# Layer 0 of a four-layer image network: depthwise windows as 8x8 blocks, odd patches copied in SBUF, halves interleaved

## Chip, cores and metric

One Trainium2 chip, 8 cores, one image for each core and no exchange between them. The metric is device time in microseconds of the slowest core. All data are float32.

## The reference

An image x of 32 channels by 128 x 128 pixels goes through four residual layers, x = x + layer(group_norm(x)), with one group for each channel. Layers 1 to 3 are 3x3 convolutions with gates and norms and aren't changed. Layer 0 is:

```python
q = conv2d(conv2d(x, q_w, 0), q_dw, 1, groups=c)
kv = conv2d(conv2d(x, kv_w, 0), kv_dw, 3, groups=2 * c)
k, v = (kv[:, :c], kv[:, c:])
qp = patchify(q, PATCH)
kp = patchify(k, PATCH)
of = jnp.fft.fft2(qp) * jnp.fft.fft2(kp)
out = jnp.fft.ifft2(of).real.astype(x.dtype)
out = unpatchify(out)
mu = out.mean(axis=1, keepdims=True)
var = ((out - mu) ** 2).mean(axis=1, keepdims=True)
out = (out - mu) / jnp.sqrt(var + 1e-05) * ln_w[None, :, None, None] + ln_b[None, :, None, None]
out = out * v
out = conv2d(out, proj_w, 0) + proj_b[None, :, None, None]
```

PATCH is 8; q_w, kv_w and proj_w are 1x1 convolutions; q_dw is depthwise 3x3 and kv_dw depthwise 7x7.

## The kernel before

**Layout.** The 128 partitions are 4 bands of 32 image rows times 32 channels. A band holds 4 rows of 16 patches. The upper half (half 0) is the first two patch rows of each band, the lower half (half 1) the other two; a half has 128 patches. Layer 0 goes through four parts (half, cc), where cc is the half of the 16 + 16 channels: (0,0), (0,1), (1,0), (1,1).

**Windows.** The raw image with 3 rows of halo comes in by DMA, and three engines write its normalized pixels as overlapping strips (kvs, 14 columns wide for each patch; qs, 10 wide), the cut_kv and cut_q functions. A product on TensorE with a piece of such a strip as the weights (8 rows x 14 = 112 pixels, or 6 x 14 = 84) and wkv as the moving 128 columns (L482) is the 1x1 convolution and a transpose at once: pixels stand on the partitions, and k and v of 16 channels for 4 bands along the free side. A window job is 4 such products into one of four PSUM banks, evicted by ScalarE (L824). The halves have 3 and 2 pieces, so parts have 12, 12, 8 and 8 kv jobs; (0,0) and (1,0) have 8 q jobs besides (L490), whose windows serve all channels.

**Depthwise steps.** Each part has four steps (patch_conv, L499). A step multiplies, channel by channel, the windows with tables that hold the 7x7 filter and, for k, the Fourier transform of a patch (L523, k and v beside each other on two column halves of TensorE, two products in sequence for the two pieces of a window), and then the q windows with the q table (L534). A step fills banks 4 + 5 or 6 + 7. ScalarE evicts k three times (L837) and v twice (L842); VectorE multiplies with q in four operations (product, L1088). The step with 4 channels has 128 patches; those of part (1,1) have 8 channels and 64 patches. Step n waits until step n - 2 is evicted. The tables are made on TensorE at the start (make_tq, make_tk) from loaded Toeplitz forms.

**Norm and projection.** For each of 4 banks of a half: inverse transform (L541), center on VectorE (sum L1098, subtraction L1100), squares on ScalarE (L854), variance (L1104), root (L858), reciprocal (L1110), product with v, already gated on GpSimd (L1439), and 1/deviation (L1113), and the sum with the bias times v (L1116 on VectorE, L1444 on GpSimd). GpSimd has applied ln_w and ln_b to v before (affine, L1431 and L1432). Then 4 transposes for each bank (L572), an eviction (L865), 16 projection products (L592). Upper half: VectorE adds to x (L1122) and takes statistics (L1125). Lower half: TensorE adds x first (add_x, L584) and VectorE takes statistics from PSUM (L1130). After all 8 banks the group norm of layer 1 follows, and its first convolution (L618).

**Order.** Every engine has its own instruction list, written by hand, with semaphores between them: nothing is reordered at run time. The raw image's place is loaded again, in another row order, by one 2 MB DMA on SyncE's queue when the strips of both halves are cut; VectorE adds proj_b to it (L1203). The weights of later layers (late) are loaded at the start to a place of their own, late constants and experts after the last depthwise step (L408, L409). TensorE's order after the tables:

```python
for n in range(len(JOBS[1, 0])):
    window_job(1, 0, n)
    if n == 2:
        inverse_early()
for b in range(LB):
    transposes(0, b)
for step in range(STEPS):
    patch_conv(1, 0, step)
    project(0, step)
```

Before this stand part (0,0)'s windows and steps, then part (0,1)'s; behind it part (1,1)'s, 5 jobs, 2 steps, 3 jobs, two inverses, 2 steps (L666 to L687).

## Time and profile before

| What | us |
|---|---|
| median of 3 runs | 341.15 (340.86 to 341.5) |
| profiled execution | 342.38 |
| its span, slowest core (7) | 340.4 |
| spans of the 8 cores | 336.1 to 340.4 |
| TensorE busy | 314.0 (92%) |
| VectorE busy | 224.7 (66%) |
| ScalarE busy | 158.1 (46%) |
| GpSimd busy | 124.7 (37%) |
| mean granted TensorE clock, core 7 | 0.975 |

The busy shares are means over the whole span. TensorE's busy time counts pipelined products from their start to a modelled end. The profiled execution is one run of its own, with the profiler on; all rows below are of it and of core 7. In the rows, PE is TensorE, PEld its weight loads, DVE VectorE, ACT ScalarE, POOL GpSimd, SP SyncE. A float32 product of TensorE that keeps its weights of 64 to 128 columns stands as two records.

### The profile page before, as it was taken

Reading aid. Unit: us, or ns where it says so; the run is one execution under the profiler, and the core shown is the slowest. Engines: PE = TensorE matmul, PEld = TensorE weight load, DVE = VectorE, ACT = ScalarE, POOL = GpSimd, SP = SyncE. Lnnn points to the kernel's source line nnn. Section 1 sums busy time; section 2 is a strip of 40 time slices with the busy share of each in tenths; the row PEclk is TensorE's granted clock in tenths of the full one; section 3 lists DMA queues with packets and bytes.
Section 4 is the critical chain, followed back from the end, with each engine's and each line's share of the span. In section 5 each row is a group of like instructions: output and inputs, shape, how many; then the busy total and the mean of one; then the engine's idle time right before and its main releaser. Section 6 shows DMA issues by size and latency. Waiting matters only on the chain.

```text
span 340.4 us, 8449 instructions; the slowest of 8 cores (336.1 to 340.4 us)
## 1 busy us (share of the span) xinstructions
PE 314.0 (92%) x3638; PEld 197.9 (58%) x3638; DVE 224.7 (66%) x432; ACT 158.1 (46%) x279; POOL 124.7 (37%) x165
## 2 busy tenths in 40 slices
PE   8499999988989997789999999997997799999996
PEld 3399999975978986467773333244432234533343
DVE  2731525078988648968536618998999897871455
ACT  1345279697749777349342043200865200386200
POOL 1340255035403335949320043320833475473100
PEclk9789999999999999979999999999999699999999
DMA  7999000006000004100000000000000000000033
GB/s 200 304 258 232 7 2 4 0 2 248 1 2 2 2 4 131 34 0 5 2 4 2 0 2 0 1 2 0 2 2 0 2 0 3 0 2 2 2 123 125
DMA packets 3270, 14.57 MB, mean 43 GB/s; under 512 B 382, under 2 KB 894, under 8 KB 2590
## 3 DMA queue, kind: packets, MB, share of 16 engines
q1 hardware_dynamic: 3186, 13.91, 13.8%
q8 instruction: 29, 0.48, 0.6%
q0 software_dynamic: 48, 0.13, 0.1%
q14 instruction: 7, 0.06, 0.1%
HBM read 11.94 MB, written 2.10 MB: 41 GB/s over the span
## 4 chain that ended last, share of the span: by engine, by line
PE 58%; DVE 24%; ACT 8%; issue 4%; DMA 3%; POOL 1%; SPq 1%; DVEq 0%; POOLq 0%
PE ps L603 25%; PE ps L482 8%; PE ps L618 6%; PE ps L523 5%; ACT arena L837 4%; DMA arena<-q_toeplitz 3%; DVE arena L1309 3%; DVE arena L1062 3%; DVE arena L1113 2%; PE ps L490 2%; PE ps L459 2%; PE ps L445 2%; DVE arena L1277 2%; DVE arena L1271 1%; DVE arena L1316 1%
## 5 line engine op out<-in xcount | busy, mean ns | idle before, releaser
L603 PE MATMUL ps<-arena,late 128*32 128x512 f32 (+3 forms) x840 | 86.4, 568 | 0.5 <-ACT arena L952 0.4
L603 PEld LDWEIGHTS ps<-arena,late 128*32 128x32 f32 x840 | 32.7, 110 | 52.5 <-issue 49.8
L1088 DVE TENSOR_TENSOR arena<-ps,arena 64x256 f32<-64x256 f32 x64 | 27.0, 423 | 28.2 <-ACT arena L837 27.7
L603 PE MATMUL ps<-arena,l3w 128*32 128x512 f32 (+3 forms) x432 | 41.7, 546 | 0.3 <-DVE arena L1062 0.3
L824 ACT ACTIVATE arena<-ps 112x512 f32<-112x512 f32 (+2 forms) x56 | 31.9, 595 | 19.2 <-PE ps L482 9.6
L819 ACT ACTIVATE arena<-xs,small 128x512 f32<-128x512 f32 (+2 forms) x27 | 18.1, 755 | 45.0 <-DVE small L1052 45.0
L482 PE MATMUL ps<-data,arena 128*112 128x128 f32 (+1 forms) x320 | 36.3, 274 | 0.2 <-DVE arena L1151 0.2
L482 PEld LDWEIGHTS ps<-data,arena 128*112 128x112 f32 (+1 forms) x320 | 35.2, 172 | 1.7 <-issue 1.6
L1407 POOL COPY arena<-arena 64x512 f32<-64x512 f32 x24 | 20.6, 860 | 38.2 <-DVE arena L1316 15.8
L523 PE MATMUL ps<-arena,tk 112*64 112x128 f32 (+3 forms) x320 | 31.6, 253 | 2.0 <-ACT arena L842 1.9
L603 PEld LDWEIGHTS ps<-arena,l3w 128*32 128x32 f32 x432 | 17.9, 108 | 24.4 <-issue 23.3
L837 ACT ACTIVATE arena<-ps 32x512 f32<-32x512 f32 (+1 forms) x48 | 28.2, 588 | 8.3 <-PE ps L523 7.3
L523 PE MATMUL ps<-arena,tv 112*64 112x128 f32 (+3 forms) x320 | 31.7, 253 | 0.0
L523 PEld LDWEIGHTS ps<-arena,tk 112*64 112x64 f32 (+1 forms) x320 | 28.7, 136 | 4.6 <-issue 2.3
L1431 POOL TENSOR_TENSOR arena<-arena,data 128x256 f32<-128x256 f32 x16 | 11.7, 729 | 49.1 <-ACT arena L842 49.1
L523 PEld LDWEIGHTS ps<-arena,tv 112*64 112x64 f32 (+1 forms) x320 | 28.7, 136 | 0.0
L1402 POOL TENSOR_SCALAR arena<-xs,small 64x512 f32<-64x512 f32 (+2 forms) x27 | 22.8, 853 | 0.9 <-DVE small L1052 0.9
L1062 DVE TENSOR_SCALAR arena<-xs,small 64x512 f32<-64x512 f32 (+2 forms) x27 | 21.4, 863 | 0.1
L618 PE MATMUL ps<-arena,late 128*32 128x192 f32 (+4 forms) x432 | 20.5, 352 | 0.3 <-DVE arena L1062 0.3
L618 PEld LDWEIGHTS ps<-arena,late 128*32 128x32 f32 x432 | 15.4, 111 | 5.8 <-issue 1.1
L1067 DVE COPY arena<-arena 64x512 f32<-64x512 f32 x24 | 10.6, 441 | 12.3 <-ACT arena L985 11.7
L424 PE MATMUL ps<-tk 128*128 128x512 f32 x30 | 17.1, 703 | 1.5 <-DVE tk L1153 1.5
(140 smaller groups left out, 484.7 us busy)
## 6 DMA issues: line engine op xcount, KB each, us to landing
xs<-x_rows SPq DMA_DIRECT2D x1, 2048.0 KB, 8.0
arena<-k_toeplitz SPq DMA_DIRECT2D x1, 1568.0 KB, 17.5
xs<-x_bands SPq DMA_DIRECT2D x3, 512.0 KB, 6.5
out<-xs SPq DMA_DIRECT2D x3, 512.0 KB, 2.8
late<-late_weights SPq DMA_DIRECT2D x1, 1376.0 KB, 26.9
tv<-v_table SPq DMA_DIRECT2D x1, 896.0 KB
arena<-experts SPq DMA_DIRECT2D x1, 720.0 KB, 6.9
tv<-v_table SPq DMA_DIRECT2D x1, 672.0 KB
```

Of the source, the lines that this page charges most:

```text
L424: nc.tensor.matmul(ps[:, bank, :], rows[:, 0:P], rows[:, 0:BANK], start=True, stop=True)
L482: last = nc.tensor.matmul(ps[0:m, job % WINDOW_BANKS, :].rearrange("p (c j g) -> p c j g", j=WJ, g=BLK)[:, :, j, :], kvs[:, WJ * wg + j, y ...
L523: last = nc.tensor.matmul(ps[NF * v:NF * (v + 1), b, c:BANK:nch], t[0:MKV[h], h, ch0 + c, :], kvt[0:MKV[h], s0:s1 + 1:s1 - s0, v, ch0 - CC ...
L603: last = nc.tensor.matmul(ps[C * r:C * (r + 1), n if bank is None else bank, W * q.start:W * q.stop], w[:, r, dx, :], buf[:, q0 + q.start: ...
L618: last = nc.tensor.matmul(o, w[:, r, dx, :], eighths(buf[:, q0 + q.start:q0 + q.stop, x0:x0 + W])[:, :, :, s0:s1], start=(dx == 0), stop=( ...
L819: nc.scalar.activation(nin[0][:, q0:q1, LEFT:LEFT + W], xq[:, q0:q1, :], ACT.Identity, bias=nmr, scale=rstd).then_inc(nin_a, 1)
L824: nc.scalar.activation(to, bank, ACT.Copy).then_inc(win_ev, 1)
L837: last = nc.scalar.activation(spec[to:to + p1 - p0, :, sub, ch0:ch0 + nch], bank[p0:p1], ACT.Copy)
L1062: nc.vector.tensor_scalar(nin[1][64:P, q0 + 1:q1 + 1, LEFT:LEFT + W], xq[64:P, q0:q1, :], rstd[64:P, :], nmr[64:P, :], ALU.mult, ALU.add). ...
L1088: last = nc.vector.tensor_tensor(part, bank[NF * s:NF * (s + 1)], part, ALU.mult)
L1402: nc.gpsimd.tensor_scalar(nin[1][0:64, q0:q1, LEFT:LEFT + W], xq[0:64, q0:q1, :], rstd[0:64, :], nmr[0:64, :], ALU.mult, ALU.add).then_inc ...
L1407: nc.gpsimd.tensor_copy(inner(hid[1], n, 0, 0, 64), inner(hid[0], n, 0, 0, 64)).then_inc(hid_l, 1)
```

## The change

Windows are made from disjoint 8x8 blocks instead of overlapping strips. The 5 x 17 blocks of a band (xn, with an 18th column of zeros) begin 3 pixels above and left of the patches, so a patch's 14x14 window lies in 2 x 2 blocks. A product now has two neighbouring blocks, 128 pixels, as its weights. That gives the windows of even patches; those of odd patches are the same numbers on other partitions: the upper 64 partitions move down and the lower 64 of the next pair move up. SyncE makes them with two SBUF to SBUF copies for each piece and part. A kv job is 4 products as before but covers 8 blocks; an extra side job for each part makes the last pair (3 or 2 products, as many small evictions).

All 16 steps now have 8 channels and 64 patches, even or odd ones. Order of the half-1 steps: even patches of both channel halves, then odd ones. The k and v tables grow to 128 rows. Jobs of (0,1) and (1,0) stand between the eight steps of the upper half; those of (1,1) in banks 4 to 7 after the inverse. The lower half has its own places for v and z. The image is loaded again in 8 parts, each behind a step, and GpSimd adds proj_b. Late weights move into the arena and load after the last step. The core of the diff:

```diff
+def window_jobs(half, cc):
+    kv = [(KV, i, mg) for mg in range(2) for i in NEW_PIECES[half]]
+    kv.insert(len(NEW_PIECES[half]), (SIDE, NEW_PIECES[half], None))
+    return kv + [(Q, row, wg) for wg in range(NQP // NWP) for row in range(2)] if cc == 0 else kv
+STEP_ORDER = [(0, cc, step) for cc in range(2) for step in range(STEPS)]
+STEP_ORDER += [(1, cc, 2 * odd + step) for odd in range(2) for cc in range(2) for step in range(2)]
+BETWEEN = spread(FIRST_JOB[0, 1], END_JOB[0, 1], STEPS) + spread(FIRST_JOB[1, 0], END_JOB[1, 0], STEPS)
...
+            def odd_windows(part):
+                for i in NEW_PIECES[part[0]]:
+                    even, odd = (kvt_flat[:, slot(i, part[1]), e] for e in range(2))
+                    sp.wait_ge(win_ev, piece_jobs(part, i))
+                    sp.dma_start(odd[0:NF], even[NF:P]).then_inc(odd_land[part], 16)
+                    sp.dma_start(odd[NF:P, 0:C * NE - BLK], even[0:NF, BLK:]).then_inc(odd_land[part], 16)
+            def x_rows(n):
+                sp.wait_ge(kv_full, n + 1)
+                sp.dma_start(flat(n), rows_in[:, BANK * n:BANK * (n + 1)]).then_inc(x_land[n], 16)
+            odd_windows((0, 0))
+            sp.wait_ge(xn_dve, 2)
+            sp.wait_ge(xn_act, 2)
+            sp.wait_ge(qs_edge, 2)
+            for n in range(STEPS - 1):
+                x_rows(n)
+            odd_windows((0, 1))
+            for n in range(STEPS - 1, CH):
+                x_rows(n)
+            odd_windows((1, 0))
+            odd_windows((1, 1))
             sp.wait_ge(kv_full, 4 * STEPS)
+            sp.dma_start(region(LATE + N_LATE_CONST, N_LATE_DATA), late_data_in).then_inc(late_land, 16)
...
+                if odd:
+                    pe.wait_ge(odd_land[part], 32 * len(NEW_PIECES[half]))
+                    if half == 1:
+                        pe.wait_ge(odd_land[0, cc], 32 * len(NEW_PIECES[0]))
+                else:
+                    pe.wait_ge(win_ev, FIRST_JOB[part] + N_KV[part])
+                if half == 1:
+                    pe.wait_ge(win_ev, N_JOBS)
...
             def transposes(half, b):
                 if half == 0:
+                    pe.wait_ge(z_dve, 2 * (b // 2) + 2)
                 else:
+                    pe.wait_ge(z_pool, LB - 1)
+                    if b >= 2:
+                        pe.wait_ge(z_dve, LB + 1)
                 for j in range(JB):
+                    patch = NEO * (j % 2) + BLK * (JB // 2 * b + j // 2)
...
+            windows(0, END_JOB[0, 0])
+            make_tk()
             pe.wait_ge(vtab_land, 32)
             pe.wait_ge(tk_ev, TK)
+            for n in range(2 * STEPS):
+                patch_conv(n)
+                windows(*BETWEEN[n])
+            inverse_early()
+            windows(FIRST_JOB[1, 1], N_JOBS)
+            for n in range(2 * STEPS, 3 * STEPS - 1):
+                patch_conv(n)
+            for bs in ((0, 1), (2, 3)):
+                for b in bs:
+                    transposes(0, b)
+                patch_conv(3 * STEPS - 1 + bs[0])
+                for b in bs:
+                    project(0, b)
+                patch_conv(3 * STEPS + bs[0])
             for b in range(2):
                 inverse_late(b)
+            patch_conv(4 * STEPS - 1)
```

ScalarE, after the upper half's steps and jobs:

```diff
+            squares(0, 0)
+            windows(FIRST_JOB[1, 1], FIRST_JOB[1, 1] + 2)
+            squares(0, 1)
+            deviations(0, 0)
+            windows(FIRST_JOB[1, 1] + 2, N_JOBS)
+            squares(0, 2)
+            deviations(0, 1)
+            patch_conv(2 * STEPS)
+            squares(0, 3)
+            deviations(0, 2)
+            patch_conv(2 * STEPS + 1)
+            deviations(0, 3)
+            patch_conv(2 * STEPS + 2)
+            for bs in ((0, 1), (2, 3)):
+                for b in bs:
+                    transposed(0, b)
+                patch_conv(3 * STEPS - 1 + bs[0])
+                patch_conv(3 * STEPS + bs[0])
             for b in range(2):
                 squares(1, b)
+            patch_conv(4 * STEPS - 1)
```

VectorE, after center(0, 0) and center(0, 1):

```diff
             for b in range(LB):
                 variance(0, b)
                 if b + 2 < LB:
                     center(0, b + 2)
                 scale(0, b)
+                if b >= 1:
+                    product(2 * STEPS + b - 1)
+            product(3 * STEPS - 1)
             dve.wait_ge(x_biased, CH)
+            add_projection(0)
+            add_projection(1)
+            product(3 * STEPS)
+            product(3 * STEPS + 1)
+            add_projection(2)
+            add_projection(3)
+            product(3 * STEPS + 2)
             for b in range(2):
                 center(1, b)
+            product(3 * STEPS + 3)
             for b in range(2):
                 variance(1, b)
+            for b in range(2):
+                scale(1, b)
```

GpSimd, from the second q cut on:

```diff
+            affine(0)
+            for n in range(1, 2 * STEPS - 1):
+                affine(n)
+                bias_x(n - 1)
+            affine(2 * STEPS - 1)
             for b in range(LB):
                 gate(0, b)
+            for n in range(2 * STEPS, 3 * STEPS):
+                affine(n)
+            for n in range(CH - 2, CH):
+                bias_x(n)
+            for n in range(3 * STEPS, 4 * STEPS - 1):
+                affine(n)
             gate(1, 0)
             gate(1, 1)
+            affine(4 * STEPS - 1)
             add_bias(0)
             add_bias(1)
```

## Rows read from the trace of the kernel before

**Rows 1.** The chain of waits, layer 0: start us, us, what ran.
```profile
21.18 10.48 PE ps L482 x96
...
38.65 6.99 PE ps L490 x64
45.63 1.92 PE ps L523 x32
...
54.92 0.44 PE ps L534 x8
...
80.97 1.10 PE ps L541 x4
...
118.11 2.01 PE ps L523 x64
120.12 0.47 PE ps L534 x16
120.59 1.87 PE ps L523 x64
...
153.86 20.52 PE ps L618 x394
```
**Rows 2.** Groups by shape, 0 to 150 us: count, busy us, mean ns, idle before.
```profile
L482 PE MATMUL ps<-data,arena 128*112 128x128 f32 x256 | 29.8, 274 | 0.2 <-DVE arena L1151 0.2
...
L824 ACT ACTIVATE arena<-ps 112x512 f32<-112x512 f32 x32 | 18.7, 598 | 9.3 <-PE ps L482 9.0
...
L1431 POOL TENSOR_TENSOR arena<-arena,data 128x256 f32<-128x256 f32 x16 | 11.7, 729 | 49.1 <-ACT arena L842 49.1
...
L482 PE MATMUL ps<-data,arena 128*84 128x128 f32 x64 | 8.4, 275 | 0.0
...
L1203 DVE TENSOR_SCALAR xs<-xs,data 128x512 f32<-128x512 f32 x8 | 3.3, 481 | 0.0
```
**Rows 3.** Timeline of ScalarE, one depthwise step's eviction: start us, us.
```profile
75.59 1.80 ACT L837 ACTIVATE arena<-ps 64x512 f32<-64x512 f32 x3
77.41 0.78 ACT L842 ACTIVATE arena<-ps 64x256 f32<-64x256 f32 x2
```
**Rows 4.** Timeline of VectorE, scale products, the last product, center, last statistics.
```profile
86.95 1.77 DVE L1113 TENSOR_TENSOR arena<-arena,small 128x512 f32<-128x512 f32 x1
...
95.32 0.69 DVE L1113 TENSOR_TENSOR arena<-arena,small 128x512 f32<-128x512 f32 x1
...
135.04 0.86 DVE L1088 TENSOR_TENSOR arena<-ps,arena 64x256 f32<-64x256 f32 x2 [0.15 <-ACT arena L837]
...
137.14 0.69 DVE L1098 TENSOR_REDUCE small<-ps 128x16 f32<-128x512 f32 x1
...
150.04 0.70 DVE L1130 BATCH_NORM_STATS2 small<-ps 128x6 f32<-128x512 f32 x1 [0.94 <-PE ps L592]
```
**Rows 5.** Timeline of TensorE, transposes and projections of the lower half.
```profile
140.81 1.95 PE L592 MATMUL ps<-arena,data 128*32 128x128 f32 x64
144.53 0.66 PE L572 MATMUL ps<-const,arena 128*128 128x128 f32 x4 [1.77 <-POOL arena L1444]
...
146.40 3.56 PE L592 MATMUL ps<-arena,data 128*32 128x128 f32 x64
```
**Rows 6.** Windows: length, busy us of PE, PEld, DVE, ACT, POOL; PEclk; DMA share, GB/s.
```profile
16.00:20.00 4.00, 4.00 (x20) 4.00 (x20) 2.20 (x4) 2.57 (x3) 4.00 (x3) 0.50 1.02 333
...
144.00:146.00 2.00, 0.85 (x6) 0.61 (x7) 1.97 (x3) 0.60 (x1) 0.48 (x1) 1.00 0.00 0
146.00:148.00 2.00, 2.00 (x36) 1.70 (x39) 0.96 (x2) 1.50 (x3) 1.47 (x11) 0.58 0.00 0
```
**Rows 7.** The same view with image and expert loads, and SyncE's timeline.
```profile
80.00:81.00 1.00, 0.16 (x4) 0.03 (x2) 0.86 (x2) 0.94 (x4) 0.11 (x1) 1.00 0.96 410
136.00:137.00 1.00, 1.00 (x6) 0.43 (x8) 0.96 (x2) 0.00 (x0) 1.00 (x2) 1.00 1.01 207
...
76.28 0.35 SPq L405 DMA_DIRECT2D xs<-x_rows  x1
```

More of the change, by code:

```diff
@@ L46 @@
 JP = W // PATCH
+NJB = JP + 2
 NPAT = 2 * JP * BLK
@@ L493, in window_job @@
-                last.then_inc(win_full, 1)
-            def windows(half, cc):
-                for n in range(len(JOBS[half, cc])):
-                    window_job(half, cc, n)
-            def patch_conv(half, cc, step):
-                end = FIRST_JOB[half, cc] + len(JOBS[half, cc])
-                n = step_number(half, cc, step)
-                ch0, nch, sub = step_part(half, cc, step)
-                b = 4 + step % 2 * 2
+                    y0 = PATCH * patch_row(half, i)
+                    for m in range(WJ):
+                        j = 2 * (WJ * (group % 2) + m) + group // 2
+                        last = nc.tensor.matmul(bank[0:MQ].rearrange("p (c j g) -> p c j g", j=WJ, g=BLK)[:, :, m, :],
+                                                qs[:, j, y0:y0 + WINQ, :].rearrange("p y x -> p (y x)"), wq, start=True, stop=True)
@@ L505, in patch_conv, with windows @@
+                last.then_inc(win_full, 1)
+            def windows(first, end):
+                for n in range(first, end):
+                    window_job(n)
+            def patch_conv(n):
+                half, cc, step = STEP_ORDER[n]
+                part = half, cc
+                ch0, sub = step_part(cc, step)
+                odd = step // 2
+                b = 4 + n % 2 * 2
                 if n >= 2:
@@ L834, in patch_conv, with windows @@
+            def windows(first, end):
+                for n in range(first, end):
+                    window_job(n)
+            def patch_conv(n):
+                half, cc, step = STEP_ORDER[n]
+                ch0, sub = step_part(cc, step)
+                bank = ps[:, 4 + n % 2 * 2, :].rearrange("p (q n c) -> p q n c", c=NCH, q=2)
                 act.wait_ge(kv_full, n + 1)
                 for p0, p1, to in ((0, NF, 0), (NRE, NF, NF), (0, NRE, NF + NRE)):
-                    last = nc.scalar.activation(spec[to:to + p1 - p0, :, sub, ch0:ch0 + nch], bank[p0:p1], ACT.Copy)
+                    last = nc.scalar.activation(spec[to:to + p1 - p0, :, sub, ch0:ch0 + NCH], bank[p0:p1], ACT.Copy)
@@ new lines, in _ @@
+            windows(0, END_JOB[0, 0])
+            for n in range(2 * STEPS):
+                patch_conv(n)
+                windows(*BETWEEN[n])
+            squares(0, 0)
[9 more added lines that the diff above has]
+            patch_conv(2 * STEPS + 1)
@@ L924, in _ @@
[L924 to L929 removed]
             for b in range(2, LB):
+                squares(1, b)
+            for b in range(2, LB):
+                deviations(1, b)
+            for b in range(LB):
                 transposed(1, b)
```

510 lines of the change are left out of this document (217 added, 293 removed).

## The prediction

> **What bounds the kernel now.** I read the chain of waits first. Up to 154 us it is layer 0, the only part that the change touches; from there on it should run as before. The chain [rows 1] falls into five stretches. From 21.2 to 45.6 TensorE alone sets the pace: 12 window jobs, the k table, 8 q jobs. From 45.6 to 81.0 come eight depthwise steps with the 12 window jobs of the second channel half between them. From 81.0 to 99.5 VectorE's layer norm of the upper half sets the pace and TensorE makes the lower half's windows beside it. From 99.5 to 137.1 come steps, projections and more window jobs. From 137.1 to 153.9 come the rest of the second norm and the projection.
>
> The groups by shape [rows 2] give the prices. A kv window job is 4 products of 0.218 us (10.48 us for 48 products), a q job 0.87 (6.99 for 8), and ScalarE takes 0.60 to evict one; one affine operation of GpSimd takes 0.73, a pair 1.5, and VectorE's eight bias additions 3.3 together. The ScalarE timeline [rows 3] has a step's eviction: three copies of 0.60 and two of 0.385, 2.6 with the gaps. On TensorE a step with 128 patches takes 1.9 + 0.44; one with twice the channels and 64 patches takes 2.01 + 0.47 and then 1.87 + 0.47 [rows 1]. So the new form of all 16 steps costs nothing: 2.4 each before and after.
>
> **Removed and added.** Kv products fall from 160 to 90 (27 for each part of the upper half, 18 for the lower), evictions of a whole bank from 56 to 36, with 10 small ones for the side blocks, taken at 0.30 each, for 128 columns, between nothing and the 0.385 of 256 columns [rows 3]. The weights of a product become 128 columns. With 84 and with 112 columns a record took the same, 275 and 274 ns [rows 2], so I take 0.218 and, as the other end, a pitch grown with the columns, 0.218 x 128/112 = 0.25; over 90 products that is 2.8 us, of which the 27 of stretch 1 (0.9) lie openly on the path. Less than 0.218 is excluded, since the 128 moving columns stay.
>
> **1. To the first step.** 27 products in place of 48 are 4.6 us off. The k table now comes last, so its last eviction (0.69) is no longer hidden under q jobs, and with its wait is 0.8 of loss. First step at 41.8 instead of 45.6. The image is cut into 8x8 blocks by three engines before 21.2, about as many elements as now; the lower blocks go to GpSimd behind its q cut, done by about 22 and first read after 61. The k and v tables grow by 480 KB each, but 1376 KB of late weights leave the early loads, so no table is later.
>
> **2. Steps 0 to 7.** TensorE: 8 x 2.4, 7 jobs of the second channel half (5.9), and 13 of the lower half (18 x 0.218 + 6.99 = 10.9), 36.0 in sum. ScalarE has 8 x 2.62 + 4.5 + 8.1 = 33.6 in the same queue order. One place stalls: step 4 needs the last kv job evicted, and that stands behind step 3's eviction and another job, 1.75 us of TensorE. Inverse at 41.8 + 37.8 = 79.65, against 80.97. So interleaving buys only 1.3 us here, but the 14 us of lower-half windows now lie ahead of the norm. GpSimd gets the 8 bias additions, no faster there (I take 0.6 to 0.86 each, from VectorE's 0.41 and the 0.73 of an affine operation scaled); the first six have room between affine pairs, one pair in each period of 3.4 us or more. SyncE's first row load waits for the second q cut, which GpSimd ends near 48 as now.
>
> **3. Norm of the upper half, steps 8 to 15.** Laid beside each other by hand, queue by queue. Inverses run from 79.65 to 83.5. TensorE's last 5 jobs (3.9) end at 87.45; ScalarE, with squares and roots between them, has evicted them at 88.55, and only then may step 8 start, since its wait names all window jobs: in PSUM at 90.5, evicted at 93.1. VectorE has centers of 1.33 from 80.75 on, variances of 0.65 and scales of 1.7 (0.27 + 0.70 + 0.70); a scale product beside a GpSimd gate takes 1.77 instead of 0.69 [rows 4], and I let one of four collide. Banks 0 and 1 are done at 93.0, product 8 at 94.75, variance 2 at 95.4. ScalarE has root 2 in its queue ahead of step 9, which has been in PSUM since 92.9, and so evicts it only by 98.3; the same once more with root 3 (variance 3 at 99.7), so step 10 is evicted at 102.6. TensorE may run two steps ahead of the evictions and no more. ScalarE copies two transposes and then evicts step 11 by 106.4. GpSimd's affine pair of step 11 ends at 107.9, and bias additions 6 and 7 stand behind it: VectorE, free since 106.5, may add no projection before 109.1. From there VectorE is full: 4 additions with statistics (1.34 each), products 12 to 14 (1.75 each), two centers, to 122.5. ScalarE's second square follows, then step 15's eviction from 123.1, and the last product ends at 125.8 against 135.9 [rows 4]: 10.1 ahead, 8.8 more than at the inverse and the largest gain.
>
> **4. Back from it.** Before, one scale (1.24) stood between the last product and the center of bank 2; now two variances (1.3), two scale products with their reciprocals, one of them beside a GpSimd sum (2.4), do: 3.7. That center starts at 129.5 against 137.1: 7.6 ahead.
>
> **5. The tail.** Each transpose now mixes patches of the even and the odd banks, so even the first waits for the third biased bank. Before, two of four banks were transposed and projected by 142.8 [rows 5]. After center 2, that third bank takes 6.25 us (135.75). Then TensorE does four transposes of 0.65, one addition of x of 1.0 and four projections of 0.98 in a row, with waits for two buffers: 8.3 us to the last statistics at full clock. But the clock: TensorE idled 1.8 us before a short transpose and again behind it, and in the next 2 us the granted clock was 0.58 where it had been 1.00, so mostly the lower of its two levels, 1.2 and not 2.4 GHz; 64 records of projection took 3.56 us where 64 had taken 1.95 [rows 5, 6]. Now TensorE idles 7 us. I take half clock for the first 4 to 5 us, as at the start [rows 6], and 10.65 us: statistics end at 146.4, and with the 3.1 from there [rows 1, 4] the convolution starts at 149.5 instead of 153.86.
>
> **The copies.** SyncE issues 20 copies of 64 partitions by 4.6 KB (295 KB), 8 row loads for one, and the late load; an issue took 0.35 with the queue free [rows 7]. Those of the first part (upper half, first channels) are needed at 49, those of the lower half at 105, more than 10 us after their jobs. The tight ones are those of the second part, (0,1): the last job is evicted at 59.1 and step 6 wants them at 68.7. The nearest row is the 64-partition load of the experts: 207 GB/s at full DMA share, where the 128-partition image had 410 [rows 7]. Four copies are then 5.7 us, landed by about 66.5, 2.2 before need; so they cost nothing, and as they are added work they can gain nothing. At 410 they would land near 63.7, which is the other end. The Trainium skill (SBUF - State Buffer, section on Door 1, the DMA port swizzle) says that partitions 0 to 63 reach only 8 of 16 ports and so half the rate; by that rule the trace agrees, 207 against 410. The late weights start near 119.6, with 2.7 MB behind them; at these rates they land by 132, 17 before need. The row loads 3 to 7 stand behind the copies in the queue; GpSimd's additions that use them have several us.
>
> **The sum.** 3.8 off, 2.5 given back in stretch 2, 8.8 off, 2.5 given back, 3.3 given back: 4.3 us. The profiled execution took 342.38 us (span 340.4), so 338.1; the median of the runs is 1.2 lower, so **336.8**. A measurement of this kernel tells about 0.2% (0.7 us) from no change.
>
> **Rivals.**
> A, a full clock in the tail. For it: from 144 to 146 the clock was still 1.00 though TensorE was busy for 0.85 of 2 us [rows 6]. Against: 7 us idle. 2.2 us better: 334.6. Chance 0.18.
> B, half clock through the whole tail. Four transposes (1.15), x (2.0), four projections (1.78) with their waits end 3.8 us later: 340.6, no real change. For it: the two transposes of rows 5 didn't keep the clock up. Chance 0.15. The Trainium skill (TensorE: Matmul & The Clock Gate, Part 4: PE-mode transpose) says that transposes don't count as busy for the clock; by that rule the tail, which starts with them, would be this case.
> C, slower: the copies. If SBUF to SBUF goes at a third of the load's rate, about 70 GB/s, since both ends are now SBUF, the last of (0,1) lands near 77.5 and step 6, behind which all of TensorE's queue stands, starts 8.8 us late: 345.6. Up to 2.2 us of lateness is free; below 94 GB/s it eats the whole gain. Nothing in the trace moves SBUF to SBUF, which speaks for it as much as against it; against it speaks that the loads, which have only one end in SBUF, already halve with half the partitions, so that it is that end and not the source that limits them. Chance 0.12.
> The forecast has 0.55; its own range is 335.0 to 338.8: 0.9 and up to 1.1 us for wider weights above, and below and above a collision more or less on VectorE (1.1 each).
>
> The range takes in A with 1 us of error below, B and the milder half of C above: 333.5 to 341.9. Faster by over 0.2%: forecast, A and a third of B, 0.78; same: the middle of B, 0.07; slower: the rest of B and C, 0.15.
>
> **What would show it.** Right: first step near 41.8; first inverse near 79.7; odd copies landed before step 6; VectorE waiting for x_biased near 107; last product near 126; transposes of the lower half all after one GpSimd addition, with a clock of 0.5 in the records; convolution near 149.5. Wrong: TensorE waiting for a DMA before step 2, 6 or 12, a step of 64 patches over 2.5 us, or an unchanged tail. A gap before the convolution that waits for the late load would also be a miss.

## The result and the profile after

| What | before | after |
|---|---|---|
| median of the runs beside each other, us | 341.39 (340.86 to 341.93) | 340.04 (339.64 to 340.25) |
| ratio, 95% interval | | 0.996 (0.9946 to 0.9975) |
| profiled execution, slowest span, us | 342.38, 340.4 | 339.64, 337.9 |
| TensorE, ScalarE, GpSimd busy, us | 314.0, 158.1, 124.7 | 304.0, 143.9, 137.8 |
| DMA, MB | 14.57 | 21.48 |

The change is faster by 1.35 us; 4.3 were forecast. The direction was right and the size was not, and the direction was luck: the 4.3 us were to come out of layer 0, which gained nothing, and what was gained came from elsewhere, as shown below.

The slowest core of the profiled execution is now core 6. First its chain of waits in layer 0, which answers to [rows 1]; start, duration, what ran:

```profile
24.53 2.68 PE ps L557 x24
27.21 6.99 PE ps L568 x64
34.20 7.15 PE ps L532 x64
41.34 0.83 issue
42.17 2.09 PE ps L597 x64
44.26 0.47 PE ps L607 x16
44.73 1.09 PE ps L557 x8
...
59.19 1.09 ACT arena L890 x2
60.42 2.08 PE ps L597 x64
...
82.17 3.58 PE ps L615 x16
```

L557 is the kv window job, L568 the q job, L532 the k table, L597 and L607 the step, L615 the inverse. The first step starts at 42.17, 0.4 later than forecast. Then read the gap between the rows: a step is 2.5 us, one window job between two steps 1.09, and ahead of step 4 (60.42) the chain leaves TensorE and goes to ScalarE's eviction of window banks. The inverse comes at 82.17 and not at 79.65; before it was at 80.97.

Groups by shape, 0 to 150 us, answering to [rows 2]:

```profile
L1501 POOL TENSOR_SCALAR xs<-xs,data 128x512 f32<-128x512 f32 x8 | 12.5, 1562 | 1.4 <-DMA xs<-x_rows 1.4
L890 ACT ACTIVATE arena<-ps 128x512 f32<-128x512 f32 x20 | 11.5, 598 | 9.4 <-PE ps L557 9.2
...
L1182 DVE TENSOR_TENSOR xs<-ps,xs 128x512 f32<-128x512 f32 x4 | 2.7, 682 | 4.4 <-POOL xs L1501 4.4
...
L894 ACT ACTIVATE arena<-ps 128x128 f32<-128x128 f32 x10 | 2.1, 279 | 0.1
```

The first line is the surprise: a bias addition on GpSimd takes 1.56 us, and the third shows who pays, VectorE, 4.4 us ahead of its first projection addition. Its timeline, answering to [rows 4], with the last product, the center of bank 2 and the last statistics:

```profile
108.01 0.86 DVE L1147 TENSOR_TENSOR arena<-ps,arena 64x256 f32<-64x256 f32 x2 [0.28 <-ACT arena L912]
113.29 0.69 DVE L1182 TENSOR_TENSOR xs<-ps,xs 128x512 f32<-128x512 f32 x1 [4.42 <-POOL xs L1501]
...
129.06 0.86 DVE L1147 TENSOR_TENSOR arena<-ps,arena 64x256 f32<-64x256 f32 x2 [0.28 <-ACT arena L912]
...
134.07 0.68 DVE L1157 TENSOR_REDUCE small<-ps 128x16 f32<-128x512 f32 x1
...
150.42 0.70 DVE L1190 BATCH_NORM_STATS2 small<-ps 128x6 f32<-128x512 f32 x1 [0.18 <-PE ps L666]
```

TensorE's timeline of the tail, answering to [rows 5]:

```profile
140.43 1.12 PE L645 MATMUL ps<-const,arena 128*128 128x128 f32 x4 [6.11 <-POOL arena L1496]
141.34 1.91 PE L658 MATMUL ps<-xs,const 128*128 128x512 f32 x2
143.05 1.06 PE L645 MATMUL ps<-const,arena 128*128 128x128 f32 x4
144.04 3.08 PE L666 MATMUL ps<-zt,data 128*32 128x128 f32 x64
```

and the windows, answering to [rows 6]; the column behind the five engines is the granted clock:

```profile
106.00:108.00 2.00, 2.00 (x40) 1.90 (x43) 0.84 (x2) 1.94 (x4) 0.59 (x1) 0.50 0.00 0
108.00:110.00 2.00, 2.00 (x58) 1.75 (x49) 0.85 (x2) 0.76 (x2) 1.15 (x2) 0.78 0.03 8
...
142.00:146.00 4.00, 4.00 (x46) 2.70 (x48) 0.00 (x0) 0.78 (x2) 0.00 (x0) 0.50 0.00 0
146.00:148.00 2.00, 2.00 (x40) 1.68 (x32) 1.40 (x2) 0.25 (x1) 0.00 (x0) 0.90 0.00 0
```

TensorE idles 6.1 us and then works its tail at 0.50, its lower level of 1.2 GHz, up to 146. This was forecast; the same low clock from 106 on, after idling 2.5 us, was not, nor a third one ahead of it: on all 16 cores of two profiles of this kernel the clock is also low between 124 and 136, where TensorE waits 4.4 us for the last product, and on 6 of the 16 near 104 to 110.

**Where did 1.35 us come from?** One core of one execution is a weak witness, since the cores reach the same instruction up to 3 us apart. So I took, on all eight cores, the start of four instructions: the first center (L1157, before L1098), the first projection addition (L1182, L1122), the last statistics (L1190, L1130), and layer 1's first convolution (L692, L618). Means over the cores, with the lowest and highest convolution, in us from the start of each core's span, for every profile of this study:

```
kernel (profiles)         center   addition  statistics  convolution
before (3)                81.9     104.6     149.7       153.5 (152.2 to 154.8)
after (2)                 82.8     112.9     149.7       153.5 (152.4 to 155.1)
e1_bias_early             82.5     108.2     146.3       150.1 (148.8 to 151.6)
e2_bias_two_ops           82.7     111.1     147.2       151.0 (149.7 to 152.0)
e3_warm_tail              82.5     112.6     147.0       150.9 (149.9 to 151.6)
e4_blocks                 88.8     118.9     154.8       158.6 (156.9 to 160.1)
c7_early_warm             82.9     108.6     145.3       149.2 (147.2 to 151.7)
c8_early_warm_two         82.7     108.3     144.7       148.6 (146.7 to 151.0)
d9_front_load             83.3     113.4     149.8       153.7 (152.8 to 155.1)
d10_copies_twice          90.7     120.7     157.1       160.9 (159.4 to 161.9)
d11_bias_vector           82.6     112.5     149.3       153.2 (152.1 to 154.7)
d12_all_warm_twice        82.4     108.1     143.5       147.3 (146.5 to 148.1)
f15 (d12 once more)       83.0     108.7     144.9       148.7 (146.5 to 151.0)
f13_none_after_3          81.5     111.6     147.9       151.7 (150.0 to 152.9)
f14_all_and_f13           80.9     106.6     143.0       146.9 (146.1 to 147.9)
```

By the first two lines layer 0, the only part whose instructions changed, gains nothing: 153.5 both times, where single profiles of before have 153.1, 153.6 and 153.9. Its first center even comes 0.9 us later than before. The addition comes later in the new order because more steps stand ahead of it, so its rows compare only among the kernels of the new order. The 1.35 us lie behind the convolution, in code that the change does not touch. Every core of these five profiles drops to the low clock once in layers 2 and 3, at one of two places. Windows of before, core 7 (the slowest), then core 0 (of the quick ones):

```profile
234.00:244.00 10.00, 7.59 (x81) 3.62 (x83) 8.67 (x17) 5.83 (x9) 6.32 (x8) 1.00 0.01 2
264.00:274.00 10.00, 8.26 (x54) 2.31 (x50) 8.60 (x17) 1.83 (x4) 5.27 (x6) 0.66 0.01 2
```

```profile
234.00:244.00 10.00, 7.60 (x69) 3.48 (x71) 8.67 (x17) 5.88 (x9) 6.37 (x8) 0.83 0.01 2
264.00:274.00 10.00, 8.27 (x82) 3.21 (x82) 8.05 (x19) 1.20 (x2) 6.77 (x8) 1.00 0.01 2
```

On core 0 it falls between 234 and 244, where TensorE is busy for 7.6 of 10 us, and convolution to end takes 183.0 us; on core 7 between 264 and 274, ahead of the long convolutions, and it takes 186.5. Over the profiles: of 24 cores of before, 12 have it at the late place (184.5 to 186.5 us from convolution to end) and 12 at the early one (182.9 to 184.1). Of 16 cores of after all 16 have it at the early one (183.0 to 184.1). The time is that of the slowest core, and the slowest spans were 340.4, 338.3 and 339.3 before and 337.9 and 338.4 after, 1.2 us apart on the mean: that is the measured gain. The spans of the executions that the ratios rest on say the same: 338.5 us or more on 67 of 304 cores of before and on 1 of 128 of after.

In some executions cores of a die show a lower clock from about 240 us to their end, which costs them 15 us or more; layer 0 is over by then, so the experiments are read by the table above first, and a ratio is given only where executions free of it on every core were timed.

### The profile page after: what moved, and what is told of

Its sections match the earlier page's. It is cut to its first block, busy times and chain, and to the rows that moved or that the text cites. A ratio compares the mean times of both kernels' runs of the same rounds, so it can differ in the third digit from the quotient of the medians.

```text
span 337.9 us, 9148 instructions; the slowest of 8 cores (335.9 to 337.9 us)
## 1 busy us (share of the span) xinstructions
PE 304.0 (90%) x3978; PEld 190.3 (56%) x3978; DVE 219.6 (65%) x418; ACT 143.9 (43%) x264; POOL 137.8 (41%) x181
## 2 busy tenths in 40 slices
DMA packets 5943, 21.48 MB, mean 64 GB/s; under 512 B 816, under 2 KB 1328, under 8 KB 5328
## 4 chain that ended last, share of the span: by engine, by line
PE 58%; DVE 25%; ACT 5%; issue 5%; DMA 3%; POOL 2%; SPq 1%; DVEq 0%; POOLq 0%
PE ps L677 25%; PE ps L692 6%; PE ps L597 5%; PE ps L557 5%; PE ps L568 4%; DMA arena<-q_toeplitz 3%; DVE arena L1346 3%; DVE arena L1147 3%; DVE arena L1121 3%; PE ps L532 2%; ACT arena L912 2%; PE ps L666 2%; PE ps L518 2%; DVE arena L1173 2%; DVE arena L1314 2%
## 5 line engine op out<-in xcount | busy, mean ns | idle before, releaser
L677 PE MATMUL ps<-arena 128*32 128x512 f32 (+3 forms) x840 | 85.2, 563 | 0.4 <-ACT arena L1011 0.4
L677 PEld LDWEIGHTS ps<-arena 128*32 128x32 f32 x840 | 30.6, 111 | 53.8 <-issue 49.7
L597 PE MATMUL ps<-arena,tk 128*64 128x64 f32 x512 | 33.0, 223 | 3.2 <-ACT arena L890 2.2
L597 PEld LDWEIGHTS ps<-arena,tk 128*64 128x64 f32 x512 | 31.1, 138 | 5.8 <-issue 5.1
L597 PE MATMUL ps<-arena,tv 128*64 128x64 f32 x512 | 33.1, 223 | 0.0
L597 PEld LDWEIGHTS ps<-arena,tv 128*64 128x64 f32 x512 | 31.1, 138 | 0.0
L692 PE MATMUL ps<-arena 128*32 128x192 f32 (+4 forms) x432 | 20.6, 352 | 0.3 <-DVE arena L1121 0.3
L557 PE MATMUL ps<-data,arena 128*128 128x128 f32 x160 | 20.1, 279 | 0.0
L692 PEld LDWEIGHTS ps<-arena 128*32 128x32 f32 x432 | 17.5, 111 | 3.9 <-issue 1.1
L557 PEld LDWEIGHTS ps<-data,arena 128*128 128x128 f32 x160 | 18.6, 192 | 1.2 <-issue 0.8
L497 PE MATMUL ps<-tk 128*128 128x512 f32 x30 | 17.8, 728 | 1.5 <-DVE tk L1197 1.5
L890 ACT ACTIVATE arena<-ps 128x512 f32<-128x512 f32 x20 | 11.5, 598 | 9.4 <-PE ps L557 9.2
```

Source lines behind the costliest of these rows:

```text
L497: nc.tensor.matmul(ps[:, bank, :], rows[:, 0:P], rows[:, 0:BANK], start=True, stop=True)
L557: last = nc.tensor.matmul(bank.rearrange("p (c j g) -> p c j g", j=WJ, g=BLK)[:, :, m, :], xn_flat[:, i, at:at + P], wkv[:, cc], start=Tru ...
L597: last = nc.tensor.matmul(ps[NF * v:NF * (v + 1), b, c:BANK:NCH], t[:, h, ch0 + c, :], kvt[:, slot_pair(half, cc, h), odd, v, ch0 - CC * c ...
L677: last = nc.tensor.matmul(ps[C * r:C * (r + 1), n if bank is None else bank, W * q.start:W * q.stop], w[:, r, dx, :], buf[:, q0 + q.start: ...
L692: last = nc.tensor.matmul(o, w[:, r, dx, :], eighths(buf[:, q0 + q.start:q0 + q.stop, x0:x0 + W])[:, :, :, s0:s1], start=(dx == 0), stop=( ...
```

## The experiments

Each is the changed kernel with one edit, and each gain below is against the convolution at 153.5.

**e1, GpSimd's last two bias additions ahead of its gates.**

```diff
+            for n in range(CH - 2, CH):
+                bias_x(n)
             for b in range(LB):
                 gate(0, b)
             for n in range(2 * STEPS, 3 * STEPS):
                 affine(n)
-            for n in range(CH - 2, CH):
-                bias_x(n)
```

> The changed kernel with bias additions 6 and 7 of GpSimd moved ahead of the upper half's gates, where GpSimd stood idle for 2.7 us; nothing else. Theory: the two additions of 1.56 us behind the affine of step 11 hold VectorE's first projection addition to 113.3 us in the changed kernel's profile, 4.4 us idle; free of them it starts near 109.3, VectorE then waits for step 12's eviction, and the last product of layer 0 ends 1 to 2.5 us earlier, at 127.5 to 129; the first convolution of layer 1 starts 1 to 2.5 us earlier than 154.3, time 337.5 to 339. Rival: ScalarE's evictions set the pace there and the wait was cover for them: last product and time within 0.7 us of the changed kernel's (340.0).

Convolution at 150.1, 3.4 us earlier, more than the 1 to 2.5 expected; ratio to before 0.988 (0.982 to 0.9945). VectorE, core 6:

```profile
106.91 0.86 DVE L1147 TENSOR_TENSOR arena<-ps,arena 64x256 f32<-64x256 f32 x2 [0.28 <-ACT arena L912]
107.80 0.69 DVE L1182 TENSOR_TENSOR xs<-ps,xs 128x512 f32<-128x512 f32 x1
```

The addition follows its product at once; the idle time of 4.42 is gone. Of the 4.7 us at the addition 3.4 last to the end of layer 0. Its place in the queue alone brings this: GpSimd has the same 12.5 us of additions to do.

**e2, the same addition as two operations, times 1.0 and plus bias.**

```diff
-nc.gpsimd.tensor_scalar(flat(n), flat(n), d("proj_b"), None, ALU.add)
+nc.gpsimd.tensor_scalar(flat(n), flat(n), 1.0, d("proj_b"), ALU.mult, ALU.add)
```

> The changed kernel with GpSimd's 8 bias additions written as times 1.0 plus proj_b, in place of plus proj_b alone. The form with two operations took 1.14 us for 960 columns in the changed kernel's profile, the one with one operation 1.56 us for 512. Theory A (the one-operation form is the slow one): an addition takes about 0.65 us, VectorE's wait in front of the first projection addition falls by 1.8 us, and the time by 0.7 to 1.8 us. Theory B (the price is that of writing in place, or of this operand): 1.56 us stays and the time stays at 340.0 within 0.7.

GpSimd's line, core 2, first of after, then of e2:

```profile
L1501 POOL TENSOR_SCALAR xs<-xs,data x8: 1561/1566/1577, 51.8 to 111.4; 128x512 f32<-128x512 f32 x8
```

```profile
L1501 POOL TENSOR_SCALAR xs<-xs,data x8: 686/692/697, 51.6 to 110.2; 128x512 f32<-128x512 f32 x8
```

One operation more makes it 2.26 times as fast, 0.69 instead of 1.56 us for 512 columns. The wait of VectorE falls from 4.4 to 2.7 us and the convolution comes 2.5 us earlier, so theory A held, with more gain than its 0.7 to 1.8. My estimate of 0.6 to 0.86 fits this form, not the one in the kernel.

**e3, six idle products in a free bank ahead of the tail.**

```diff
             for b in range(2, LB):
                 inverse_late(b)
+            keep_warm(LB + 3, 6)
```

> The changed kernel with 6 products of 512 columns, whose result is thrown away, on TensorE into bank 7 between the last inverse and the lower half's transposes, where TensorE idles from 134.3 to 140.4 us with the clock falling to 0.50. Theory (the half clock makes the tail): with the clock at 1.00 when the third biased bank arrives, the tail from there to the first convolution of layer 1 takes 11.6 us instead of 13.8, time 337.5 to 338.3; if the 6 products outlast the idle stretch at the low clock they add up to 1 us. Rival (semaphore waits between TensorE and ScalarE with two buffers make the tail): clock 1.00, tail still 13 us or more, time within 0.7 of 340.0.

Timeline of TensorE, core 2:

```profile
132.03 6.15 PE L497 MATMUL ps<-tk 128*128 128x512 f32 x12
138.02 1.02 PE L658 MATMUL ps<-xs,const 128*128 128x512 f32 x2
138.88 0.66 PE L645 MATMUL ps<-const,arena 128*128 128x128 f32 x4
139.37 1.02 PE L658 MATMUL ps<-xs,const 128*128 128x512 f32 x2
140.23 0.60 PE L645 MATMUL ps<-const,arena 128*128 128x128 f32 x4
140.76 1.96 PE L666 MATMUL ps<-zt,data 128*32 128x128 f32 x64
```

The idle products (L497) fill the gap; behind them everything runs at the higher clock: projections 1.96 where after has 3.08, transposes 0.66 where it has 1.12. The convolution comes 2.6 us earlier. So the low clock cost at least 2.6 us of the tail (the idle products may cost something themselves); my rival A had put 2.2 on it.

**e4, the window jobs in blocks behind steps 3 and 7 instead of between the steps.**

```diff
-BETWEEN = spread(FIRST_JOB[0, 1], END_JOB[0, 1], STEPS) + spread(FIRST_JOB[1, 0], END_JOB[1, 0], STEPS)
+BETWEEN = [(FIRST_JOB[p], END_JOB[p] if n == STEPS - 1 else FIRST_JOB[p]) for p in ((0, 1), (1, 0)) for n in range(STEPS)]
```

> The changed kernel with the window jobs of (0,1) in one block behind step 3 and those of (1,0) in one block behind step 7, instead of one to four behind each of the eight steps; copies and everything else as in the changed kernel. Theory (each change between steps and window jobs costs TensorE 0.1 to 0.2 us and interleaving hides little): first inverse at 80.4 to 81.5 us instead of 82.2, time 338.3 to 340.0. Rival (interleaving hides ScalarE's evictions behind window products and is worth its price): first inverse at 84 us or later, time 341.5 to 343.

5.1 us later at the convolution, 6.0 at the first center. My theory fell here. The rival's first inverse, at 84 or later, held (86.2 on core 5), but not its mechanism: it spoke of ScalarE's evictions, for which TensorE waits 0.8 us there. Its long waits up to the inverse, core 5:

```profile
PE ps L597 <- DMA arena<-arena: 4.4, 1, 4.4
PE ps L607 <- DVE arena L1147: 1.6, 1, 1.6
```

Interleaving is what hides the copies: with the jobs in a block, the step that reads the copied windows stands 4.4 us waiting for them. It is a necessary part of this change: without it layer 0 is 5.1 us longer.

**a5 and b6, both kernels as they are, once more.**

> The changed kernel as it is, once more, as the base for the runs beside it. Theory (the change gains only about 0.3 us up to the first convolution of layer 1; the other 1 us of the measured gain is a low TensorE clock that some cores of the kernel before had near 265 to 295 us, in that one execution): the first convolution starts at 153.6 plus or minus 0.3 as a mean over the cores, the rest of the kernel takes 183.0 to 184.1 on every core, the ratio to before lies between 0.995 and 1.000. Rival (the rest is faster because of the change): the ratio stays at 0.996 or below and before shows the low clock near 265 again.

> The kernel before, once more, for its profile alone. Theory: where on the time line a core drops to the low clock in layers 2 and 3 changes from one execution to the next, so the rest of the kernel (from the first convolution of layer 1 to the end) is 183 to 184 on most cores here, where the first profile had 184.7 to 186.5 on five of eight. Rival: the same five or so cores are again at 184.7 or more, so the kernel before has this cost as such and the change took it away. First convolution at 153.9 on the mean in both.

After: 153.5 at the convolution, 183.3 to 184.1 behind it on every core, ratio 0.9956 (0.9938 to 0.9973): the theory's numbers, but the ratio is the rival's too. Before: 153.1, with 3 of 8 cores at 184.5 or more behind it. Which cores have the late drop changes, as the theory said; that before has some again is the rival's point. Each was half right.

**c7 and c8, e1 and e3 together, then with e2.**

> Bias additions 6 and 7 ahead of the gates, and six idle products in bank LB + 3 before the tail, together. Alone the first moved the first convolution of layer 1 from 153.6 to 150.1 on the mean, the second to 150.9. Theory (two separate stretches, a wait on GpSimd at 109 and a low clock from 140 on, so the gains add up): 147.4, and a kernel time of about 334, 0.98 of before. Rival (with the earlier finish the second gain is partly taken by another wait, such as the late weights or the third biased bank): 148.5 or more, 0.984 or above.

> The same with GpSimd's bias addition in its form of two operations (times 1.0, plus bias). Theory: with the two additions ahead of the gates nobody waits for them, so the faster form brings under 0.5 us more than c7_early_warm: 147.0 to 147.4. Rival: GpSimd's queue is late all along stretch 2, its affine operations then come earlier by 6 us in sum and the steps with them: 146 or less.

149.2 and 148.6 on the mean, ratios 0.985 (0.981 to 0.989) and 0.986 (0.983 to 0.989). Neither reached 147.4: by the means c7's rival held, and c8 came later than its theory and its rival both. By core they fall apart: four cores of c8 with no low clock behind the first step are at 146.7 to 147.7, the others at 148.8 to 151.0, all with a clock below 0.9 in a stretch from 104, 128 or 136 on. So the gains seem to add up where the clock holds; the cores sorted themselves, which d12 was to test. From c7 to c8 e2's edit brings 0.6 us, less than the cores of one profile differ.

**d9, the seven jobs between the first steps as 2, 2, 2, 1 instead of 1, 2, 2, 2.**

```diff
-BETWEEN = spread(FIRST_JOB[0, 1], END_JOB[0, 1], STEPS) + spread(
+BETWEEN = [(FIRST_JOB[0, 1] + a, FIRST_JOB[0, 1] + b) for a, b in ((0, 2), (2, 4), (4, 6), (6, 7))] + spread(
```

> The seven window jobs of the second channel half are put between the first four steps as 2, 2, 2, 1 instead of 1, 2, 2, 2. Theory (TensorE waits 1.4 us ahead of step 4 because ScalarE must first evict step 3 and then two window banks): one bank fewer stands there, so the wait falls by 0.6 us or more and the first center on VectorE, 82.9 us as a mean over the cores of the changed kernel, comes at 82.2 or earlier. Rival (ScalarE is behind all along stretch 2, so the wait only moves to another step): 82.6 to 83.2.

Center 83.3, no gain, just past the rival's 82.6 to 83.2, but not for its reason; ratio 0.997 (0.995 to 0.999). Waits of TensorE from 41 to 83, core 0:

```profile
PE ps L597 <- ACT arena L890: 1.9, 1, 1.9
```

It is still one wait at step 4, and it grew from 1.4 to 1.9: one job less after step 3 saves ScalarE 0.5 us of eviction and TensorE 0.9 us of work that covered the wait. TensorE waited for ScalarE nowhere else up to the inverse.

**d10, the six copies of part (0,1) a second time.**

```diff
             odd_windows((0, 1))
+            sp.wait_ge(odd_land[0, 1], 32 * len(NEW_PIECES[0]))
+            odd_windows((0, 1))
```

The steps then wait for twice the count.

> The six copies of part (0,1) are issued a second time after they have landed, and step 6 waits for both. Theory (they were issued by 62.9 us and landed by about 68, some 3 us ahead of step 6 at 70.7; copies go at about 250 GB/s, 1.7 MB in 7 us with their issues and 5 us to landing): the second set lands near 77, step 6 starts some 6 us late and the first convolution of layer 1 is 4 to 6 us later than 153.6. Rival (copies are slow and were landed only just before step 6, by chance): 9 us or more later. Rival 2 (copies far faster than I think, or much room): under 2 us.

7.4 us later, between the theory and its first rival. The first set had landed at 66.1 on core 4, when SyncE, which waits for it, issues the second; TensorE wanted it at 69.8, so the true slack is 3.7 us, and the second set landed at 75.9. That issue, TensorE's wait, and the windows (core 4; behind PE, PEld, DVE, ACT, POOL stand the clock, the share of the DMA engines and GB/s):

```profile
66.14 0.46 SPq L458 DMA_DIRECT2D arena<-arena  x1
```

```profile
PE ps L599 <- DMA arena<-arena: 6.1, 1, 6.1
```

```profile
72.00:76.00 4.00, 0.10 (x2) 0.13 (x4) 0.00 (x0) 0.00 (x0) 0.00 (x0) 0.66 1.00 241
76.00:80.00 4.00, 4.00 (x77) 4.00 (x79) 0.00 (x0) 0.39 (x1) 3.49 (x4) 0.50 0.30 107
```

The wait is 6.1, as the theory had it, and the first center comes 7.8 us late. The other 1.7 fit the clock, which is 0.50 in the 4 us after TensorE stood still. So a wait can have two prices. The copies go at 241 GB/s with all engines busy.

**d11, the bias additions back on VectorE, at the wait.**

```diff
+            for n in range(CH):
+                dve.wait_ge(x_land[n], 16)
+                nc.vector.tensor_scalar(flat(n), flat(n), d("proj_b"), None, ALU.add).then_inc(x_biased, 1)
             dve.wait_ge(x_biased, CH)
             add_projection(0)
```

and `bias_x` taken out of GpSimd's list.

> One part of the change undone: the eight bias additions are back on VectorE, ahead of the first projection's addition, where it idled 4.4 us for GpSimd. Theory (VectorE does them in 3.3 us, as before): the first addition 1.1 us earlier than in the changed kernel, 111.6 on the mean instead of 112.7, and the first convolution at 152.5; GpSimd, freed of 12.5 us, brings at most 0.5 more, since in stretch 2 nobody waits for its affine operations. Rival (GpSimd's late affine operations held the steps up): 151.5 or less.

The addition came at 112.5 and the convolution at 153.2, 0.4 and 0.3 us earlier than in after: less than the theory's 1.1 each, and nothing of the rival. The eight took this long (core 4):

```profile
108.34 4.12 DVE L1243 TENSOR_SCALAR xs<-xs,data 128x512 f32<-128x512 f32 x8
```

4.12 us where before had 3.3 [rows 2]; the first of the eight took 0.917 instead of 0.48, with the first of a GpSimd pair running beside it. So moving the additions to GpSimd, as the change does it, brings nothing that can be told from the 0.8 us by which profiles of before differ; with e1's place for the last two it gains 3.1 over this kernel.

**d12 and f15, c8 with six more idle products ahead of the third late inverse.**

```diff
+            pe.wait_ge(x0_add, 3)
+            keep_warm(inv_bank(1, 2), 6)
             for b in range(2, LB):
                 inverse_late(b)
```

> c8_early_warm_two with six more idle products in bank 2 ahead of the lower half's third inverse, where TensorE idles 4.4 us near 126. Theory (the spread of the first convolution over the cores of c8_early_warm_two, 146.7 to 151.0, is the low clock that some cores had from about 104 and from about 128 on; the cores without one were at 146.7 to 147.7): the low clock at 128 goes, all cores that have none at 104 are at 147.5 or earlier, the mean falls from 148.6 to 147.8 or less. Rival (the idle products are in the way of the inverse or don't keep the clock up): 148.5 or more.

> d12_all_warm_twice as it was, once more, beside f14_all_and_f13. Theory: 147.3 plus or minus 0.4 for the convolution and again no core with a low clock before it, since idle products now cover both places where TensorE stood idle longest; where a core has one near 104 (that place has no idle products) it is 1 to 3 us later. Rival (it was chance): several cores at 149 or more.

The first time no core had a low clock behind the first step and all were at 146.5 to 148.1. The second time four were at 146.5 to 147.6 and four at 149.4 to 151.0, as f15's rival had it, these four with a low clock from 104 to 112, where no idle product stands; behind 112 none had it. Core 1 of f15, columns as above:

```profile
104.00:108.00 4.00, 1.53 (x41) 1.35 (x40) 3.05 (x7) 3.89 (x8) 1.33 (x2) 0.88 0.00 0
108.00:112.00 4.00, 4.00 (x100) 3.56 (x94) 3.54 (x7) 1.94 (x4) 1.33 (x2) 0.69 0.02 4
```

So behind 112 the clock held in both executions, with idle products there, and the first one was clean at 104 by chance. Ratios 0.984 (0.979 to 0.988) and 0.985 (0.983 to 0.987). The Trainium skill (TensorE: Matmul & The Clock Gate, Part 1: The HAM clock gate) says that the number of products that a kernel runs at the low clock when it starts varies from run to run; here the same varies behind a gap in the middle, so the trace agrees in kind.

**f13, the seven jobs as 2, 2, 3, 0.** As in d9, with

```diff
+for a, b in ((0, 2), (2, 4), (4, 7), (7, 7))
```

> The window jobs of the second channel half between the first four steps as 2, 2, 3, 0 in the changed kernel. Theory (the job that step 4 needs stands in ScalarE's queue behind the eviction of step 3 as long as any job follows step 3; d9_front_load therefore had a wait of 1.9 us there instead of 1.4): with no job behind step 3 the wait goes, the first center comes 1.2 to 1.5 us earlier than the 82.8 of the changed kernel, 81.3 to 81.6 on the mean, and the convolution at 152.0 to 152.4. Rival (with three jobs in one place ScalarE and the two steps' buffers make TensorE wait elsewhere): 82.4 or later.

Center 81.5, convolution 151.7, 1.8 us earlier; ratio 0.988 (0.986 to 0.991). The only wait of TensorE left up to the inverse is the one ahead of the first step (core 0):

```profile
PE ps L597 <- issue: 0.8, 1, 0.8
```

That confirms d9's reading: the last job that step 4 needs must not stand behind the eviction of step 3.

**f14, this and d12 together; f16, before a third time.**

> The same order of jobs in d12_all_warm_twice. Theory: the gains add up, the first convolution at 145.9 to 146.2 on the mean, where d12_all_warm_twice had 147.3. Rival: the earlier center only makes VectorE wait for step 8, whose evictions set the time, 147 or later.

> The kernel before, once more, for its profile. Theory: it again has some cores (of 8: five in the first profile, three in the second) on which the rest of the kernel takes 184.5 us or more with a low clock between 262 and 300, and the changed kernel, with none of 16, has not; the 1 us that it is faster comes from there. Rival: chance, and there is none here.

f14 is the best version: 333.8 us beside 341.55, ratio 0.978 (0.975 to 0.980), convolution at 146.9, every core at 147.9 or earlier. The forecast was 145.9 to 146.2, the rival's 147 or later: it came between them. Five of its cores still have a low clock near 104. Against d12 that is 0.4 us earlier and against f15, the same kernel as d12, 1.8, so what f13's order adds here is not settled. f16 has four cores with the late drop, as the theory said.

## Why the prediction was wrong

Step by step, on the profiled cores:

```
                          forecast   measured   step's own error
first step                41.8       42.17      +0.4
first inverse             79.65      82.17      +2.1
first projection addition 109.1      113.29     +1.7
last product              125.8      129.92     -0.1
center of bank 2          129.5      134.07     +0.4
first convolution         149.5      154.26     +0.2
```

In sum the convolution was 4.8 us later than forecast, which is the forecast gain and a little more. The steps that failed are 2 and 3.

**Step 1** held to 0.4. The wider weights cost next to nothing: 24 records in 2.68 us are 0.223 a product, against 0.218.

**Step 2 is mis-sized, +2.1.** 8 steps of 2.5 instead of 2.4 are 0.9; the window jobs between them took 18.5 instead of 16.8, since a job costs 0.89 in a row but 1.09 where it stands alone between two steps, so each change of kind costs 0.2; the stall that I had foreseen ahead of step 4 was 1.4 instead of 1.75. I had costed handovers at nothing. These sizes are read from the chain of core 6; no run changes the handovers alone. f13 shows that the stall itself was not needed. One sum was also wrong, without effect: ScalarE's work on the lower half's windows adds up to 7.8, not 8.1.

**Step 3 failed at one term, the price of a bias addition.** I had scaled it from the durations of VectorE and of a GpSimd operation with two inputs to 0.6 to 0.86 us; it took 1.56, and two of them stand ahead of the first projection addition:

```profile
110.15 3.10 POOL L1501 TENSOR_SCALAR xs<-xs,data 128x512 f32<-128x512 f32 x2
```

The forecast had 1.2 for the two. The difference is 1.9 us, more than the step's whole error, and e2, whose additions take 0.69, has the convolution 2.5 us earlier; the rest of the step, with ScalarE's roots in the way of the evictions of steps 9 and 10, came 0.3 us better than laid out. I had foreseen who would wait for whom, at 106.5 to 109.1, and e1 shows that this wait cost 3.4 us in all. A low clock before the tail, at 104 on some cores and near 128 on all, was in no step of mine; how much of the 4.8 us it makes is not known.

**Steps 4 and 5** held: the way back was 4.15 against 3.7 and the tail from the third biased bank 13.9 against 13.75, with the low clock as forecast. The clock was 0.50 behind the transposes and rose only after projections had run. The Trainium skill (TensorE: Matmul & The Clock Gate, Part 4: PE-mode transpose) has transposes not count as busy; by that rule the trace agrees, as it would with a low clock left by the idle time alone. The tail took as long as the forecast had it, not as long as rival B. Rival B's 340.6 came out within 0.6 of the measured time by another way, and is not borne out. Rival A's mechanism is shown by e3: 2.6 us were to be had.

**The copies** cost nothing, as forecast; the slack was 3.7 us and not 2.2, and rival C's point of decision was real, since d10 went past it and lost 7.4 us. Their rate was 241 GB/s with all engines busy, somewhat above the 207 of a load into 64 partitions and far below the 410 of one into 128 [rows 7]. The Trainium skill (SBUF - State Buffer, section on Door 1, the DMA port swizzle) gives 64 partitions half the ports and so half the rate; the trace agrees only roughly, 241 being 0.59 of 410, and copies between the two halves were in flight in both directions.

**The rest of the kernel** was to run as before. It did not, by 1.2 us of the slowest core, and that is the whole gain. That before has the late drop on half of its cores and after on none of 16 is shown; what decides the place on a core is not. Of the 88 cores that can be read in the other profiles of the new order 4 have it (core 0 of f14: 185.2 us). So the place goes with the order ahead of it, though not always. No run here forces a core to the one place or the other, so the cause stays open.

## What to carry to other kernels

A producer's place in a hand-written queue can matter more than its price (3.4 us for the place here, 2.5 for the price): look for the one instruction that others wait for and put it ahead of what nobody waits for yet. In a two-engine loop, the last job that a later step needs belongs ahead of the eviction of the step before it. And where TensorE idles ahead of a critical stretch (6.1 us here), price the stretch at both clock levels and try idle products in a free bank; then look on every core, and in a second execution, where the clock is still low. Last, compare the start of one common instruction over all cores before crediting a small gain to the change.

## What was not expected of the hardware

- GpSimd's addition of one number for each partition to 128x512 float32 took 1.56 us as one operation and 0.69 as two (multiply by 1.0, then add).
- After 6.1 us of standing still, TensorE's next 4 us ran at 0.50, in a stretch (76 to 80 us, d10) where it then had work without a gap.
- An execution of one unchanged kernel differs from the next in which cores lose the clock, and by 4 us on a core: the same kernel had its convolution at 146.5 to 148.1 on eight cores once and at 146.5 to 151.0 the next time.
- In d11 one of VectorE's eight bias additions, beside a GpSimd operation, took 0.917 us; the median was 0.476.
